# Attention operands of both units prepared behind their retention, with one pass of statistics for two norms and queries and keys side by side

**Trace summary.** One profiled execution on the slowest core, in us unless ns is written; L12 is line 12 of the kernel. 1 busy time (PEld: TensorE's weight loads), 2 busy tenths in 40 slices (PEclk: granted clock), 3 DMA queues, 4 the chain that ended last, 5 costly groups with the idle time before them and its releaser, 6 DMA issues.

```text
span 304.4 us, 5265 instructions; the slowest of 8 cores (299.2 to 304.4 us)
## 1 busy us (share of the span) xinstructions
PE 248.0 (81%) x2010; PEld 135.8 (45%) x2010; DVE 184.0 (60%) x412; ACT 136.7 (45%) x263; POOL 63.1 (21%) x124
## 2 busy tenths in 40 slices
PE   0679998499699996699455779799998998999792
PEld 0335776367445785467221132243333332244592
DVE  1495855642376855535626957559999997620125
ACT  1131216143122124145130047669997995876740
POOL 4550000331100000331348411211212121210013
PEclk9997999589779999589755555769999997899998
DMA  7920000000000000000051003120100100110002
GB/s 150 295 119 0 3 2 0 0 2 0 0 1 0 2 3 0 0 2 0 0 158 48 3 3 107 52 56 6 27 18 4 30 15 2 20 23 0 1 3 69
DMA packets 6553, 9.35 MB, mean 31 GB/s; under 512 B 896, under 2 KB 5760, under 8 KB 6400
## 3 DMA queue, kind: packets, MB, share of 16 engines
q1 hardware_dynamic: 6528, 9.01, 11.1%
HBM read 4.29 MB, written 0.52 MB: 16 GB/s over the span
## 4 chain that ended last, share of the span: by engine, by line
PE 54%; DVE 27%; ACT 6%; issue 4%; DMA 3%; SPq 2%; POOL 2%; POOLq 0%; DVEq 0%; ACTq 0%
DVE mx L1110 12%; PE bank L658 7%; PE bank L502 6%; PE bank L641 6%; PE bank L465 5%; PE bank L453 5%; PE bank L558 4%; PE bank L565 3%; PE bank L487 3%; DMA pack<-first 2%; SPq L392 2%; DVE xh_a L178 2%; PE bank L704 2%; ACT prob_a L850 2%; PE bank L482 2%
## 5 line engine op out<-in xcount | busy, mean ns | idle before, releaser
L1110 DVE TENSOR_REDUCE mx<-bank 128x2 f32<-128x512 f32 x128 | 79.2, 682 | 21.9 <-PE bank L624 21.5
L850 ACT ACTIVATE prob_a<-bank 128x512 f32<-128x512 f32 x128 | 67.6, 616 | 9.2 <-PE bank L641 8.9
L624 PE MATMUL bank<-k_rows,q_rows 32*128 32x256 bf16 x256 | 48.7, 323 | 6.3 <-DMA k_rows<-part_a 3.3
L658 PE MATMUL bank<-prob_a,v_ones 128*8 128x256 f32 x512 | 43.5, 416 | 0.2
L641 PE MATMUL bank<-q_rows,k_rows 32*128 32x256 bf16 x256 | 38.7, 299 | 5.5 <-DVE mx L1110 4.6
L641 PEld LDWEIGHTS bank<-q_rows,k_rows 32*128 32x128 bf16 x256 | 11.6, 94 | 38.7 <-ACT prob_a L850 27.8
L1052 DVE TENSOR_TENSOR scratch<-bank,pack 128x512 f32<-128x512 f32 x32 | 20.2, 683 | 11.6 <-PE bank L453 11.4
L170 POOL TENSOR_TENSOR var<-mv,eps 128x4 f32<-128x4 f32 x10 | 2.0, 199 | 112.9 <-DVE mv L163 112.9
L624 PEld LDWEIGHTS bank<-k_rows,q_rows 32*128 32x128 bf16 x256 | 16.0, 102 | 14.8 <-DVE mx L1110 10.1
L482 PE MATMUL bank<-pack,xh_a 128*128 128x128 f32 x24 | 5.7, 383 | 15.7 <-DVE xh_a L178 15.7
L814 ACT ACTIVATE scratch<-bank,pack 128x512 f32<-128x512 f32 x16 | 11.0, 687 | 16.1 <-PE bank L558 16.1
(11 more groups left out here) (134 smaller groups left out, 378.9 us busy)
## 6 DMA issues: line engine op xcount, KB each, us to landing
q_rows<-part_a SPq DMA_DIRECT2D x12, 128.0 KB, 2.3
k_rows<-part_a SPq DMA_DIRECT2D x12, 128.0 KB, 2.4
pack<-third SPq DMA_DIRECT2D x1, 1286.0 KB, 14.0
pack<-fourth SPq DMA_DIRECT2D x1, 909.0 KB, 15.7
pack<-second SPq DMA_DIRECT2D x1, 901.0 KB, 10.9
pack<-first SPq DMA_DIRECT2D x1, 580.0 KB, 6.8
x<-x SPq DMA_DIRECT2D x2, 256.0 KB, 5.1
out<-y_s SPq DMA_DIRECT2D x4, 128.0 KB, 1.8
```

The source lines that it names most:

```text
L624: m = nc.tensor.matmul(A_BANK[(a * QUADS + j) % 3][:, i * L:(i + 1) * L], head(q_rows[u], j)[:, t, q0:q0 + P], head(k_rows[u], j)[:, t, s ...
L658: m = nc.tensor.matmul(PV_BANK[32 * j:32 * j + VW, (T % 2) * L:(T % 2 + 1) * L], v_ones[u][:, 2 * s + k, QUADS * t + j], prob_a[T % 2][:, ...
L850: nc.scalar.activation(prob_a[T % 2][:, b_head(f)].rearrange("p k q -> p (k q)"), B_BANK[n % 3][:], ACT.Exp, scale=AE ** -0.5).then_inc(b_ ...
L1110: nc.vector.tensor_reduce(mx[a // TILES][:, :, a % TILES, j], A_BANK[(a * QUADS + j) % 3][:].rearrange("p (q k) -> p q k", q=2), AX.X, ALU ...
```

**Old kernel.**

| what | before |
|---|---|
| times, 3 runs | 305.12, 305.60, 305.84 us; median 305.6 us |
| the profiled execution | 306.16 us; its span on the slowest core 304.4 us (cores 299.2 to 304.4 us) |
| mean granted TensorE clock of the cores | 0.851 to 0.872 of full speed |
| busy: PE, DVE, ACT, POOL | 248.0 us (81%), 184.0 us (60%), 136.7 us (45%), 63.1 us (21%) |
| chain that ended last, by engine | PE 54%, DVE 27%, ACT 6%, issue 4%, DMA 3%, SP queue 2%, POOL 2% |
| maxima of attention (DVE, line 1110) | 128 instructions, 79.2 us, 682 ns each |
| exponentials (ACT, line 850) | 128 instructions, 67.6 us, 616 ns each |

**Computes.**

```python
def _L0_attn_ref(X, ...):                    # two retention layers
    for i in range(LAYERS):
        Y = _msr(_layernorm(X, ln1_w[i], ln1_b[i]), ...) + X
        h = gelu(_layernorm(Y, ln2_w[i], ln2_b[i]) @ ffn_w1[i] + ffn_b1[i])
        X = h @ ffn_w2[i] + ffn_b2[i] + Y
    return X

def _L0_ffn_ref(x, ...):                     # attention, 32 heads of 4, and an expert per core
    xn = (x - mean(x)) / sqrt(var(x) + 1e-05) * ln_g + ln_b
    q, k, v = (xn @ wq), (xn @ wk), (xn @ wv)         # split into heads
    p = softmax(q k^T / sqrt(4))
    o = (p v) @ wo + x
    return gelu(o @ w1[e] + b1[e]) @ w2[e] + b2[e]

x = _layernorm(x + _L0_attn_ref(x, ...))     # the stack's norm, no gain or bias
x = _layernorm(x + _L0_ffn_ref(x, ...))
```

**Patch.** Nothing of what is computed is left out. The second norm's variance is taken from the first's: of a row with variance v the stack's norm has the variance v/(v+e), so attention's root is (v(1+e)+e^2)^-0.5, applied to the same centred sum. The addition of the stack's input moves from VectorE behind the second layer's feed-forward to GpSimd ahead of it. Both units' preparation is now five pieces, that of unit 1 four places behind that of unit 0, all but its last ahead of slot 0; this last one (the values) stands ahead of slot 1. Queries and keys have a bank each, and their matmuls, copies and subtractions stand next to each other. The second part's rest of the keys goes from GpSimd to VectorE. The multiplication by the inverse of the softmax sums of the first three sequences goes from VectorE to GpSimd. The buffers of unit 1's operands are no longer shared with the retention's, and the clearing of them stands in its second layer.

```diff
-PREP_PLACE = (1, 1)
+PREP_AT = 0
+PREP_STEPS = 5
+V_AT = 1
-PREP_AT = 3
-PREP_SLOTS = 9
...
-    for k in range(PREP_SLOTS):
-        pieces.append((LAYERS * STEPS + PREP_PLACE[0] + k * PREP_PLACE[1], ("prepare", 0, k)))
+    for u in range(UNITS):
+        for k in range(PREP_STEPS - u):
+            pieces.append((LAYERS * STEPS + u * LAG + PREP_AT + k, ("prepare", u, k)))
     pieces = [piece for _, piece in sorted(pieces, key=lambda p: p[0])]
     for i in range(LAST_SLOT):
-        if 0 <= i - PREP_AT < PREP_SLOTS:
-            pieces.append(("prepare", 1, i - PREP_AT))
+        if i == V_AT:
+            pieces.append(("prepare", 1, PREP_STEPS - 1))
         pieces.append(("slot", i))
...
-        operands = [attention_operands(0)]
+        operands = [attention_operands(0), attention_operands(1)]
...
-            def stack_terms(u, i):
+            def stack_terms(u, q, i):
...
-                for q in range(PARTS):
-                    sp.wait_ge(a_part_done[i][q], u + 1)
...
+                sp.wait_ge(a_part_done[i][q], u + 1)
...
+                for t in range(TERMS):
+                    if part_of[t] == q:
+                        sp.dma_start(dst[t::STRIDE], part_a[u][:, i, q]).then_inc(a_stacked[u][i], 16)
...
             def prepare(u, k):
-                b = PREP[u]
-                if u > 0 and k in (2, 3, 5, 7):
-                    after_maxima(PREP_AT + k)
+                if k == 1:
+                    pe.wait_ge(xh_done, u + 1)
+                    turn(TURNED[u], lambda c: xh_a[u][:, c], x_turn)
                 if k == 2:
-                    pe.wait_ge(xh_done, u + 1)
-                    turn(b, lambda c: xh_a[:, c], x_turn)
-                if k == 3:
...
-                    nc.tensor.matmul(b[:], w["a_wqk"][:, 0], hT_a[:], start=True, stop=True).then_inc(qk_mm[0], 1)
-                if k == 5:
-                    pe.wait_ge(a_part_left[0], u + 1)
-                    nc.tensor.matmul(b[:], w["a_wqk"][:, 1], hT_a[:], start=True, stop=True).then_inc(qk_mm[1], 1)
-                if k == 7:
-                    pe.wait_ge(a_part_left[1], u + 1)
-                    project(b, hT_a, w["a_wv"], av_mm)
+                    for i in range(2):
+                        nc.tensor.matmul(QK[u][i][:], w["a_wqk"][:, i], hT_a[u][:], start=True, stop=True
+                                         ).then_inc(qk_mm[i], 1)
+                if k == 4:
+                    project(VALUES[u], hT_a[u], w["a_wv"], av_mm)
...
+                    b2 = w["b2"][:, l].unsqueeze(1).to_broadcast([P, NC, D])
+                    if l < LAYERS - 1:
+                        nc.gpsimd.tensor_tensor(resb[u][:], res[u][:], b2, ALU.add).then_inc(resb_done, 1)
+                    else:
+
+                        nc.gpsimd.tensor_tensor(resb[u][:], res[u][:], b2, ALU.add).then_inc(resb_part, 1)
+                        pool.wait_ge(resb_part, u + 1)
+                        nc.gpsimd.tensor_tensor(resb[u][:], resb[u][:], x1[u][:], ALU.add).then_inc(resb_done, 1)
                 if (l, s) == (LAYERS - 1, SUM):
+                    pool.wait_ge(an_var, u + 1)
+                    nc.gpsimd.tensor_tensor(rstd_a[u][:], var_a[u][:], minus_half[:], ALU.pow).then_inc(an_root, 1)
                     norm_root(u, norm_no(LAYERS))
...
-                    if tuple(at) == (1, 0, ROOT_1):
-                        set_ones(0)
+                    if at[0] == 1 and at[2] == ROOT_1:
+                        set_ones(at[1])
...
                     dve.wait_ge(f_res, n)
-                    nc.vector.tensor_tensor(resb[u][:], res[u][:], x1[u][:], ALU.add).then_inc(x_summed, 1)
-                    dve.wait_ge(x_summed, u + 1)
-                    stats(u, resb[u], norm_no(LAYERS))
-                    normalise(nc, dve, resb[u], x1[u], mv[u], rstd[u], n_root[u], norm_no(LAYERS), x1_ready)
+                    stats(u, res[u], norm_no(LAYERS))
+                    dve.wait_ge(n_stat[u], norm_no(LAYERS))
+                    nc.vector.tensor_scalar(var_a[u][:], mv[u][:, :, 1], 1.0 + EPS, EPS * EPS, ALU.mult, ALU.add
+                                            ).then_inc(an_var, 1)
 
             def prepare(u, k):
                 if k == 0:
-                    dve.wait_ge(x1_ready, u + 1)
...
-                    layer_norm_stats(nc, dve, x1[u], bn_a[u], mv_a[u], an_half, an_seen, an_stat, u + 1)
+                    normalise(nc, dve, res[u], xh_a[u], mv[u], rstd_a[u], an_root, u + 1, xh_done)
                 if k == 1:
-                    if u > 0:
-                        dve.wait_ge(x_turn, u)
-                    normalise(nc, dve, x1[u], xh_a, mv_a[u], rstd_a[u], an_root, u + 1, xh_done)
-                for i in range(2):
-                    if k == 4 + 2 * i:
-                        if i == 1 or u > 0:
-                            dve.wait_ge(a_part_done[1 - i][2], u + i)
+                    normalise(nc, dve, res[u], x1[u], mv[u], rstd[u], n_root[u], norm_no(LAYERS), x1_ready)
+                if k == 2:
+                    for i in range(2):
                         dve.wait_ge(a_part_done[i][0], u + 1)
-                        nc.vector.tensor_tensor(left[:], PREP[u][:], part_a[:, i, 0], ALU.subtract
+                        nc.vector.tensor_tensor((left, left_k)[i][u][:], QK[u][i][:], part_a[u][:, i, 0], ALU.subtract
                                                 ).then_inc(a_part_left[i], 1)
+                if k == 3:
+                    dve.wait_ge(a_part_done[1][1], u + 1)
+                    nc.vector.tensor_tensor(part_a[u][:, 1, 2], left_k[u][:], part_a[u][:, 1, 1], ALU.subtract
+                                            ).then_inc(a_part_done[1][2], 1)
...
-                nc.vector.tensor_tensor(att[s][:], att_n[:, c], att_d[:, c], ALU.mult).then_inc(att_done, 1)
```

More of the change, by code:

```diff
@@ L78 @@
 LAG = 4
-PREP_PLACE = (1, 1)
+PREP_AT = 0
+PREP_STEPS = 5
+V_AT = 1
 LEAD = 5
-PREP_AT = 3
-PREP_SLOTS = 9
 MAX_AT = [MT * (g + 1) + 1 for g in range(MAXIMA)]
+MAX_F = 0
 COLLECT_AT = [LEAD + TILES * (h + 1) + 1 for h in range(OURS)]
@@ L221, in build @@
                                      (("bn_a", (6,)), ("mv_a", (2,)), ("var_a", ()), ("rstd_a", ())))
[L223 to L226, removed]
+        xh_a, hT_a, left = two("xh_a", [P, NC, D]), two("hT_a", [P, UNIT]), two("left", [P, UNIT])
+        part_a = two("part_a", [P, 2, PARTS, UNIT], BF16)
+        left_k = two("left_k", [P, UNIT])
         mx = [sb(f"mx{h}", [P, 2, TILES, QUADS]) for h in range(OURS)]
@@ L248, in build @@
             rstd = two("rstd", [P, NC], stack=rs)
-            xh = xh_a, sb("xh1", [P, NC, D], stack=rs)
-            hT = hT_a, sb("hT1", [P, UNIT], stack=rs)
+            xh, hT = xh_a, hT_a
             k_rot, q_rot = two("k_rot", [P, UNIT], stack=rs), two("q_rot", [P, UNIT], stack=rs)
@@ L256, in build @@
             v_pad = two("v_pad", [P, NC, RH, 2 * RE], stack=rs)
-            gate_t = left, sb("gate_t1", [P, UNIT], stack=rs)
+            gate_t = left
             gate = two("gate", [P, UNIT], stack=rs)
@@ L268, in build @@
         y_gained = xh
-        operands.append(attention_operands(1))
         q_rows, k_rows, v_ones = zip(*operands)
@@ L299, in build @@
             "y_mm squared y_done var_mm g_sd g_root roots_done spread_mm y_scaled z_done")
[L300 to L304, removed]
+        o_mm, o_res, resb_part, resb_done, f1_mm, gelu_done, f2_mm, f_res = sems(
+            "o_mm o_res resb_part resb_done f1_mm gelu_done f2_mm f_res")
+        an_var, an_root, xh_done, x_turn, hT_done = sems("an_var an_root xh_done x_turn hT_done")
         qk_mm = sems("aq_mm ak_mm")
@@ L307, in build @@
         a_part_left = sems("aq_left ak_left")
-        a_stacked = sems("aq_stacked ak_stacked")
+        a_stacked = [sems(f"aq_stacked_{u} ak_stacked_{u}") for u in range(UNITS)]
         av_mm, av_ready = sems("av_mm av_ready")
@@ L313, in build @@
             "m_part0 m_left_done m_part1 m_part2 m_turn mT_done m_in")
-        sums_inv, att_done, att_turn, attT_done, ao_mm, oT_done = sems(
-            "sums_inv att_done att_turn attT_done ao_mm oT_done")
+        sums_inv, att_done, last_done, att_turn, attT_done, ao_mm, oT_done = sems(
+            "sums_inv att_done last_done att_turn attT_done ao_mm oT_done")
         af1_mm, a_gelu, af2_mm, x_b2_done, y_sum = sems("af1_mm a_gelu af2_mm x_b2_done y_sum")
@@ L334, in build @@
         OUT_BANK = [PV_BANK, bank[4], bank[6], bank[1]]
-        PREP = (bank[0], SHARED)
+        ACT_QUEUE = ()
+        QUEUED = [(0,) if u in ACT_QUEUE else (0, 1) for u in range(UNITS)]
+        TURNED, QK, VALUES = (bank[2], SHARED), ((bank[0], bank[1]), (bank[4], bank[5])), (PV_BANK, bank[6])
         def chunk(t, c):
@@ L380, in load @@
                 sp.dma_start(dst, src).then_inc(done, 16)
-            def stack_terms(u, i):
+            def stack_terms(u, q, i):
                 part_of, dst = (Q_PART, K_PART)[i], (q_rows[u], k_rows[u])[i]
-                sp.wait_ge(ones_set, u + 1)
```

(105 more changed lines are left out.)

10 lines of the change are left out of this document (3 added, 7 removed).

**Forecast.** The prediction took a dependent chain to bound the kernel first, and the slots after it. Its terms, 4.0 + 7.7 + 0.3 = 12.0 us gained, gave 293.6 us, between 290.0 and 298.5 us.

**Effect.** The edit saved 2.6% of the run time.

The changed kernel takes 298.0 us in the median of four times (296.8, 297.9, 298.2 and 318.6 us; 297.9 us without the last) against 305.5 us; the ratio, taken without the last, is 0.9742 with a 95% interval of 0.9709 to 0.9774. The profiled execution took 296.8 us, its span on the slowest core is 295.0 us (cores 287.8 to 295.0), and the cores' mean granted clocks are 0.870 to 0.902.

What follows compares the result with a forecast made beforehand.

Steps and rivals of the forecast that it cites:

- Start of the maxima: Ahead of slot 0: unit 0's operands land about 4 us earlier, first maximum near 162 us, some 0.7 us gained.
- Slots with maxima alone: The five slots from the first maximum: 20 reductions in 12.1 us where it was 15.5 us; 3.3 us gained.
- Six slots with unit 1's work taken out: The six slots behind those five: 26.5 us falls to 20.4 or 15.2 us without unit 1's blocks; 7.7 us taken.
- The multiplication: Multiplication by the inverse softmax sums, moved from VectorE to GpSimd: some 0.3 us gained.
- The prediction's strongest way to be wrong: Later slots: clock stays at half, 26 slots at 0.9 us more, about 23 us lost, 317 us; slower given 0.05.

Runs made afterwards that it cites:

- the first four: The changed kernel with the clearing moved (292.3 us), multiplication back on VectorE (298.6 us), two norms again (307.5 to 310.9 us), unit 1's operands among the slots (297.9 us).
- the last two experiments: The kernel before with only the norms merged (301.7 us), and with only the multiplication moved to GpSimd (307.8 to 310.7 us).

**Why the prediction was right in its direction and 4.4 us too low.**

The prediction gave 293.6 us, 290.0 to 298.5; the kernel takes 298.0 us, near the upper end. The largest cause of the 7.5 us that it is faster is the merged norm: put into the kernel before alone it gave 301.7 instead of 306.0 us, and with it taken out of the changed kernel the first maximum came 7.6 us later on a like core, and the four cores that kept their clock ended 5.9 to 9.1 us later. The second is the multiplication on GpSimd: over the stretch with the first two divisions the median of the cores fell from 37.7 to 33.9 us, and it was 33.9 us, on the four cores that kept their clock, when this was the only thing changed. But put back on VectorE in the changed kernel it cost only 0.7 us of the one time taken (298.6 us). Against them stands one cost, the early clearing of unit 1's buffers: with it moved the changed kernel took 292.3 us.

The mean span over the cores of all executions, without pairs of neighbouring cores of which one had a mean clock under 0.84, orders the parts in the same way:

| kernel | cores | mean span, us |
|---|---|---|
| before, on the chips of the first four and of the last two experiments | 38, 32 | 301.1, 300.7 |
| before, norms merged | 22 | 296.8 |
| before, multiplication on GpSimd | 22 | 297.3 |
| changed | 28 | 290.9 |
| changed, two norms computed again | 22 | 297.3 |
| changed, multiplication on VectorE | 30 | 292.3 |
| changed, unit 1's operands in the slots | 18 | 291.4 |
| changed, clearing moved | 30 | 288.3 |

Cores of one kernel spread by 1.4 to 4.5 us (standard deviation), so that differences of 3.4 us (multiplication, alone), 3.9 and 6.5 us (merged norm, alone and taken out) and 2.6 us (clearing) are clear of chance, while the 1.5 us for the multiplication put back and the 0.6 us for the place of unit 1's work are not.

- **Start of the maxima** (the prediction: about 162 us, 0.7 us sooner). It is 162.0 us in the median, but 0.7 us later than before. The reason given for the place was right: unit 1's chain, its projections at half clock, ends ahead of slot 0 and not the landing of unit 0's operands. These land at 157.8 us in the median instead of 160.6 us, 2.8 us sooner where 4 was forecast, and 4.4 us sooner counted from the retention's last sum. What the prediction left out is that the retention itself ends 1.5 us later.
- **Slots with maxima alone** (3.3 us): 2.6 us.
- **Six slots with unit 1's work taken out** (7.7 us): 7.5 us. The clock rose within them, as said: it is at full for good, up to the divisions, from 180.1 to 190.6 us on the eight cores instead of from 196.2 to 203.4 us. (One bound of this step is added up wrongly: six slots of 2.5 us are 15.0 and not 15.2 us; the term taken lies inside either.) But the step credits the place of unit 1's work with it, and that is only part of the truth: with this work back in the slots, in the changed kernel, they took 24.7 instead of 19.1 us, while the first maximum came 3.3 us sooner, and the time was 297.9 us, no different from the change. So the place was worth 2.4 us in the median span and nothing in the time.
- **The multiplication** (0.3 us) was mis-sized: the stretch with the first two divisions became 4.0 us shorter between the medians of the cores. The prediction counted instructions of 0.42 us. What the profile of the kernel before shows is a TensorE busy 3.51 us of 5 while VectorE divides and multiplies, and a clock of 0.66 in the 5 us behind. With the multiplication back on VectorE in the changed kernel the stretch took 35.0 us on the five cores where the clock held and 40.2 us on the three where it fell, instead of 33.9 us.
- **The clearing of the buffers** is the step that failed: it is in the diff and in no term of the sum. GpSimd's 8 us of clearing stretch VectorE's normalisation of unit 1 from 1.11 to 3.99 us on core 0; TensorE, which waits for it, is busy 1.45 us of 4, and its clock is 0.57 in the stretch behind. The hold-up is on all eight cores, the fall of the clock on three of them; these ended their retention at 140.5 to 142.5 us, and the kernel's time is that of the slowest core. With the clearing beside the masked scores neither is there, and the kernel took 292.3 us, 5.6 us less than 297.9 us.

The prediction's strongest way to be wrong, a clock at half through the later slots, did not happen: between 200 and 210 us the granted clock is 1.00. That the sum comes near the median core's result, 12.0 against 12.5 us of span, is luck: 3.7 us too little for the multiplication stand against 1.4 us too much at the start, 0.7 us in the slots with maxima alone, 0.2 us in the six slots and 0.9 us lost in stretches that it left out. The slowest core gains only 9.4 us of span, and the timed kernel 7.5 us; with the clearing moved the slowest core gains 14.2 us (304.4 to 290.2 us), so this shortfall is the clearing and its spread over the cores.

Behind the last division, from the twelfth to the sixteenth copy, the change gives back 0.8 us in the median and 3.2 us from slowest core to slowest core. Before, six cores took 22.6 us there (the others 23.3 and 25.0). After, two cores take 22.6 us with no fall of the clock, five take 24.2 us with 3.4 us at the half level, and the slowest takes 26.5 us with 10.3 us at it:

```profile
261.00:264.00 3.00, 2.81 (x31) 0.91 (x32) 0.00 (x0) 2.06 (x4) 1.55 (x3) 0.79 0.00 0
264.00:267.00 3.00, 2.89 (x28) 0.54 (x24) 0.00 (x0) 2.74 (x5) 0.00 (x0) 0.50 0.00 0
```

With the clearing moved all eight cores take 24.2 us there. Why the clock falls in this place, and longer on that core, was not tried and stays open.

**What to carry to other kernels.**

Moved "free" work is not free by its engine's idle time: look at what runs on its neighbours in the new place, and at whether TensorE waits for that. A short wait on TensorE's path can cost several times its own length through the clock, and on some cores only (here the same multiplications cost 1.0 us on five cores and 6.3 us on three); so read all cores, and not the slowest alone. And when several parts are changed together, price each by itself in both directions, since the part that a change is named for may be worth the least.

**What the runs showed of the hardware.**

**VectorE beside GpSimd's clearing.** Of VectorE's instructions beside the clearing only the tensor-scalar normalisation, SBUF to SBUF in f32, was held up; one of its four pieces on core 4 took 3.2 us, where the four together take 1.11 us alone. The addition of two SBUF tensors kept its 0.69 us, and the masks, which read a bank, their 2.48 us for four. The Trainium skill, "SBUF — State Buffer", section "Who interferes with whom", says that tensor-scalar can enter a two-port mode in which it contends with GpSimd for a shared pair of ports, that whoever issues first has the pair for its whole instruction and that the other blocks, while an instruction with two SBUF inputs contends only with a GpSimd instruction that reads SBUF. This case's trace agrees on both: 3.99 against 1.11 us, and 0.69 us beside a clearing. The trace of core 0 adds that the wait can outlast the clearing that it began beside: the normalisation began at 87.54 us, beside the second of three clearings (to 89.99 us), and ended at 91.53 us, 0.6 us behind the end of the third. So it was on seven cores; on core 6 two of the four pieces were done before the third clearing had ended.

**The clock.** A stretch in which TensorE was busy 1.45 us of 4 was followed by a clock of 0.57 on core 0, and stretches busy 1.74 and 1.48 us of 4 by 0.50 on cores 5 and 6; on the other five cores the clock stayed at 1.00. In the same stretch of the kernel with the clearing moved core 0 was busy 3.97 us of 4, and the clock stayed at 1.00. With the multiplication on VectorE 3.51 us busy of 5 at the first division was followed by 0.54 on core 0; two more cores took as long as it (40.2 us from the sixth to the twelfth copy of products), and the other five went on without a fall (35.0 us).
